# Norming text tokens in the structure tree, gathering them normed, and preparing image tokens for all pairs at once

**Trace summary.** How to read it: one execution, slowest core, us unless ns; L and a number is a source line. 1 busy time by engine, 2 the same in 40 slices (tenths; PEclk the granted TensorE clock), 3 DMA queues, 4 the chain that set the end, 5 groups by cost and what they waited for, 6 DMA issues and landing times.

```text
span 1432.2 us, 40302 instructions
## 1 busy us (share of the span) xinstructions
PE 1268.0 (89%) x14839; PEld 939.1 (66%) x14839; DVE 983.7 (69%) x2271; ACT 745.2 (52%) x1661; POOL 644.8 (45%) x705
## 2 busy tenths in 40 slices
PE   4999749991499999999999999999718999999998
PEld 2777525551367767777777777777517888888887
DVE  5553278787477877778777787778765666666665
ACT  2443222220266666666666666666325666666665
POOL 1232577005268778877788777887300000000000
PEclk9955869995699999999999999999859999999999
DMA  8300011000000000000000000000003333333332
GB/s 101 58 6 4 19 23 24 1 4 2 2 6 6 6 3 4 4 4 4 2 4 4 4 2 4 4 2 0 1 26 110 102 123 101 98 110 118 98 98 69
DMA packets 51712, 48.64 MB, mean 34 GB/s; under 512 B 40624, under 2 KB 46512, under 8 KB 47568
## 3 DMA queue, kind: packets, MB, share of 16 engines
q1 hardware_dynamic: 49616, 45.89, 12.1%
q0 software_dynamic: 2048, 2.10, 0.8%
HBM read 42.81 MB, written 2.98 MB: 32 GB/s over the span
## 4 chain that ended last, share of the span: by engine, by line
PE 80%; DVE 13%; ACT 4%; issue 2%; DMA 1%; POOL 0%; SPq 0%; DVEq 0%; ACTq 0%; POOLq 0%
PE bank L1676 11%; PE bank L1694 11%; PE bank L1544 9%; PE bank L1518 9%; PE bank L1576 5%; PE bank L1532 4%; PE bank L1355 3%; DVE arena L464 3%; PE bank L1559 3%; PE bank L1456 2%; ACT arena L1029 2%; PE bank L1342 1%; PE bank L1322 1%; PE bank L1447 1%; PE bank L1448 1%
## 5 line engine op out<-in xcount | busy, mean ns | idle before, releaser
L1107 ACT ACTIVATE arena<-bank,b_col 128x266 f32<-128x266 f32 x576 | 233.0, 483 | 144.7 <-PE bank L1676 144.6
L595 DVE TENSOR_TENSOR arena<-arena 128x532 f32<-128x532 f32 x256 | 179.2, 710 | 121.8 <-ACT arena L1107 109.4
L1029 ACT ACTIVATE arena<-bank 128x798 f32<-128x798 f32 x192 | 160.6, 837 | 93.2 <-PE bank L1518 92.0
L1518 PE MATMUL bank<-arena 64*128 64x133 f32 x2304 | 180.0, 288 | 10.8 <-ACT arena L1029 10.2
L1676 PE MATMUL bank<-arena,w_both 64*128 64x133 f32 x2304 | 176.3, 291 | 0.9 <-DVE arena L583 0.9
L903 POOL COPY arena<-hn_t 128x133 f32 (+1 forms) x32 | 9.6, 302 | 353.9 <-PE bank L1676 349.8
L1518 PEld LDWEIGHTS bank<-arena 64*128 64x128 f32 x2304 | 145.9, 187 | 33.0 <-ACT arena L1029 15.1
L1694 PE MATMUL bank<-arena,w_s 128*64 128x133 f32 x2304 | 165.3, 283 | 0.0
L1676 PEld LDWEIGHTS bank<-arena,w_both 64*128 64x128 f32 x2304 | 145.0, 189 | 24.4 <-ACT arena L1107 11.7
L464 DVE TENSOR_SCALAR arena<-bank,score_c 128x798 f32<-128x798 f32 (+2 forms) x128 | 103.7, 830 | 75.8 <-PE bank L1544 75.7
L1544 PE MATMUL bank<-arena,mix 64*64 64x399 f32 x1536 | 150.9, 507 | 0.0
(11 more groups left out here) (329 smaller groups left out, 2339.5 us busy)
## 6 DMA issues: line engine op xcount, KB each, us to landing
arena<-gate_table SPq DMA_DIRECT2D x32, 1064.0 KB
arena<-hn_t SPq DMA_DIRECT2D x32, 66.5 KB, 1.8
out_dram<-arena SPq DMA_DIRECT2D x64, 32.0 KB
arena<-in_x_dram SPq DMA_DIRECT2D x1, 1344.0 KB, 15.9
arena<-in_x_dram SPq DMA_DIRECT2D x1, 1328.0 KB, 18.5
w_both<-in_L_ffn_W1p_dram SPq DMA_DIRECT2D x2, 512.0 KB
h_txt<-root_table,arena POOLq DMA_INDIRECT x64, 2.4
out_dram<-arena SPq DMA_DIRECT2D x64, 1.2 KB
```

Source lines behind the costliest of these rows:

```text
L595: nc.vector.tensor_tensor(h, h, gates[par][:, e].unsqueeze(1).to_broadcast([P, 2, 2, N]), ALU.mult).then_inc(ev("weighted"), 1)
L1029: nc.scalar.activation(sq[i % 2][(u + i // 2) % 2], psum[:, 0:2, 0:W], ACT.Square).then_inc(ev("sq_done"), 1)
L1107: nc.scalar.activation(hg[e][:, c].rearrange("p (b n) -> p b n", b=2), psum[:, 2 * (e % 3):2 * (e % 3) + 2, c * N:c * N + N], ACT.Gelu, bi ...
L1518: ins = mm(bank[half.start // D][:, x * N:x * N + N], kbd[u][half].rearrange("p s h k -> p (s h k)")[:, lo:lo + P], q[u][half, b, :], star ...
```

**Old kernel.**

- time, median of 3 runs: 1441.99 us (1433.79 to 1442.0)
- profiled execution: its own time; its span: 1433.96 us; 1432.2 us
- TensorE matmul, busy share of the span: 89%
- VectorE / ScalarE / GpSimd: 69% / 52% / 45%
- granted TensorE clock, 150 to 200 us / 220 to 320 us / 340 to 380 us: 0.70 / 1.00 / 0.50
- chain that ended last: TensorE / VectorE / ScalarE: 80% / 13% / 4%

**Reference program.**

```python
h_img  = gelu(einsum('bnk,kd->bnd', patches, weight) + bias)          # [64, 5, 64]
h = layer_norm(comp_emb[leaf_ids], gamma, beta)                       # [2048, 8, 64]
while h.shape[1] > 1:                                                 # three levels
    cat = concatenate([op_emb[ops], h[:, 0::2], h[:, 1::2]], -1)
    h = layer_norm(cat @ W_bin + b_bin, gamma, beta)
out = h[:, 0][x_txt];  h_txt = where(x_txt > 1, out, 0)               # [64, 128, 64]
h = concatenate([h_img, h_txt], 1)                                    # [64, 133, 64]

x = (h - mean(h)) / sqrt(var(h) + eps)                                # the first norm, per token
q, k, v = split(x @ w_qkv.T + b_qkv)                                  # 8 heads of 8
qgr, kgr = qr(q).Q, qr(k).Q                                           # of [133, 8], per head
# three scores from q.k and qgr.kgr, batch norm, 1x1 convolution, softmax, @ v, @ w_proj.T + b_proj
h = h + attention
h = h + shared_ffn(norm(h)) + top2_of_8_experts(norm(h))
```

**Modification.** In the tree, each root is now also normed without gain and bias (`root_moments`, `root_norm`), and `b_proj` is added to the raw root; both rows, 512 bytes together, go to the table. One gather per sequence brings both. The norm of gathered rows and the text half of the bias add after the gather are gone; the image half of the bias add sits between two gathers. The image tokens are normed once, turned for all pairs, and their queries, keys and Gram are made for all pairs ahead of the first stage; `factorise` adds that Gram to the text one. The first stage turns gathered rows straight from where they land, and its groups are 10, 10, 8 and 4 pairs. `keep_warm` is gone. Events that happen once share four semaphores. `bp_all` is loaded at the start instead of with the later weights.

```diff
@@ SyncE, GpSimd: store, tree, gather
-                    sp.dma_start(root_dram.rearrange("(i u s) d -> i s u d", u=2, s=P)[s - 2], lv_g[2]).then_inc(
-                        ev("roots_stored"), 16)
+                    sp.dma_start(root_dram.rearrange("(i u s) x d -> i s u (x d)", u=2, s=P)[s - 2],
+                                 root_rows.rearrange("p u x d -> p u (x d)")).then_inc(ev("roots_stored"), 16)
...
+                    nc.gpsimd.tensor_tensor(root_rows[:, :, 1, :], root_raw, bp_all[:, :].unsqueeze(1).to_broadcast([P, 2, D]),
+                                            ALU.add).then_inc(ev("roots_ready"), 1)
...
                 nc.gpsimd.indirect_dma_start(
-                    out=h_txt[:, b, :], out_offset=None, in_=root_dram,
+                    out=token_rows[:, b].rearrange("p x d -> p (x d)"), out_offset=None,
+                    in_=root_dram.rearrange("s x d -> s (x d)"),
                     in_offset=bass.IndirectOffsetOnAxis(ap=txt_idx[:, b:b + 1], axis=0)).then_inc(
-                        ev(f"gathered{b // 16}"), 16)
+                        ev(f"gathered{GROUP_OF[b // 2]}"), 16)
+                if b == B - 9:
+                    pool.wait_ge(*once("hn_ready"))
+                    nc.gpsimd.tensor_tensor(h_tok[:, :, :], h_tok[:, :, :],
+                                            bp_all[0:2 * TOK, :].unsqueeze(1).to_broadcast([2 * TOK, PAIRS, D]),
+                                            ALU.add).then_inc(once("h_biased")[0], 1)
...
-            nc.gpsimd.tensor_tensor(h_txt[:, :, :], h_txt[:, :, :], bp_all[:, :].unsqueeze(1).to_broadcast([P, B, D]), ALU.add)
@@ ScalarE, first stage
-                    nc.scalar.activation(st_txt[u], hn_txt[:, bass.ds(2 * s, 2), :], ACT.Identity)
-                    nc.scalar.activation(st_tok[u], hn_tok[:, bass.ds(s, 1), :].to_broadcast([2 * TOK, 2, D]),
-                                         ACT.Identity).then_inc(ev("staged"), 1)
...
+                    act.wait_ge(ev("hs_mm"), s + 1)
+                    nc.scalar.activation(hn_t[:, bass.ds(s, 1), 0:TXT], bank[u][:, 0:TXT].unsqueeze(1),
                                          ACT.Identity).then_inc(ev("hn_t_ready"), 1)
+            def copy_roots(g, lo, hi):
+                act.wait_ge(ev(f"gathered{g}"), 32 * (hi - lo))
+                nc.scalar.activation(h_txt[:, 2 * lo:2 * hi, :], token_rows[:, 2 * lo:2 * hi, 1, :], ACT.Identity).then_inc(
+                    ev("h_copied"), 1)
@@ VectorE: in the tree; the image tokens ahead of the first stage; the first stage
+            def root_moments(s):
+                dve.wait_ge(ev("roots_raw"), s + 2)
+                nc.vector.tensor_reduce(mark[:, 0:1], eps_col[:, :], AX.X, ALU.max)
+                for u in range(2):
+                    ins = nc.vector.bn_stats(root_st[:, u, :], root_raw[:, u, :])
...
+                for u in range(2):
+                    ins = nc.vector.bn_aggr(root_mv[:, u, :], root_st[:, u, :])
+                ins.then_inc(ev("root_moments"), 1)
+            def root_norm(s):
+                dve.wait_ge(ev("root_std"), s + 1)
+                nc.vector.reciprocal(root_inv, root_std).then_inc(ev("root_inv"), 1)
...
+                for u in range(2):
+                    ins = nc.vector.tensor_scalar(root_rows[:, u, 0, :], root_raw[:, u, :], root_mv[:, u, 0:1],
+                                                  root_inv[:, u:u + 1], ALU.subtract, ALU.mult)
+                ins.then_inc(ev("roots_normed"), 1)
...
+            ch.step(nc.vector.tensor_tensor(
+                ytok, bank[5][:, 0:TOK * D].rearrange("p (t h c) -> p h t c", t=TOK, h=H),
+                b_top[:, :].rearrange("p (h c) -> p h c", h=H).unsqueeze(2).to_broadcast([P, H, TOK, HD]), ALU.add))
+            for t in range(TOK):
+                ch.step(nc.vector.tensor_tensor(outer if t else gtok, ytok[:, :, t, :].unsqueeze(3).to_broadcast(shape),
+                                                ytok[:, :, t, :].unsqueeze(2).to_broadcast(shape), ALU.mult))
+                if t:
+                    ch.step(nc.vector.tensor_tensor(gtok, gtok, outer, ALU.add))
...
-                    nc.vector.tensor_copy(hs[u][:, 0:TXT], bank[u][:, 0:TXT])
-                    for b in range(2):
-                        ins = nc.vector.tensor_copy(hs[u][b * D:b * D + D, TXT:N],
-                                                    bank[u][b * D:b * D + D, TXT + b * TOK:TXT + b * TOK + TOK])
...
-                    nc.vector.tensor_tensor(qkt[p1], bank[4 + p1][0:TOK, 0:2 * P].rearrange("p (a b) -> p a b", a=2),
@@ TensorE: the image tokens; the first stage
+            pe.wait_ge(*once("hn_ready"))
+            for t in range(PAIRS):
+                for b in range(2):
+                    ins = mm(bank[4][b * D:b * D + D, 2 * TOK * t:2 * TOK * (t + 1)], hn_tok[:, t, :],
+                             ident[0:2 * TOK, 0:2 * TOK], start=True, stop=True)
+            ins.then_inc(once("tok_turned")[0], 1)
+            pe.wait_ge(*once("top_tok"))
+            for t in range(TOK):
+                for x in range(2):
+                    ins = mm(bank[5][x * D:x * D + D, t * D:t * D + D], top[:, t].rearrange("p a b -> p (a b)"),
+                             wqk_top[:, x, :], start=True, stop=True)
...
-                    pe.transpose(bank[u][:, 0:TXT], st_txt[u].rearrange("p a b -> p (a b)"), ident[:, :])
-                    pe.transpose(bank[u][:, TXT:TXT + 2 * TOK], st_tok[u].rearrange("p a b -> p (a b)"),
-                                 ident[0:2 * TOK, 0:2 * TOK]).then_inc(ev("hs_mm"), 1)
+                    for b in range(2):
+                        ins = mm(bank[u][b * D:b * D + D, 0:TXT], token_rows[:, 2 * s + b, 0, :], ident[:, :],
+                                 start=True, stop=True)
...
-                    mm(bank[2 + p1][:, 0:2 * P], hs[p1][:, 0:TXT], w, start=True, stop=True)
-                    mm(bank[4 + p1][0:TOK, 0:2 * P], hs[p1][:, TXT:N], w, start=True, stop=True).then_inc(ev("qk_mm"), 1)
+                    mm(bank[2 + p1][:, 0:2 * P], hn_t[:, s - 1, 0:TXT],
+                       wqk_pair[:, :, :].rearrange("p a b -> p (a b)"), start=True, stop=True).then_inc(ev("qk_mm"), 1)
...
-            def keep_warm(n):
-                for _ in range(n):
-                    mm(bank[0][:, :], ident[:, :], w1_both[:, 0:2, :].rearrange("p a b -> p (a b)"), start=True, stop=True)
-            for g in range(4):
-                if g == 0:
-                    pe.wait_ge(ev("hn_ready"), 1)
-                keep_warm(10 if g else 6)
-                slots(pe, 8 * g, max(8 * g, 4), 8 * g + 8, PAIRS + 2 if g == 3 else 8 * g + 8, 2, first)
+            for g, (lo, hi) in enumerate(GROUPS):
+                pe.wait_ge(ev(f"gathered{g}"), 32 * (hi - lo))
+                for t in range(lo, PAIRS + 2 if hi == PAIRS else hi):
+                    first(t, t % 2)
@@ end of the file
+GROUPS = ((0, 10), (10, 20), (20, 28), (28, PAIRS))
```

More of the change, by code:

```diff
@@ L215, in build @@
         lv_h = [one([8, D]), one([4, D]), one([2, D])]
-        lv_g = [one([8, D]), one([4, D]), one([2, D])]
+        root_rows = one([2, 2, D])
+        root_raw = one([2, D])
+        root_st = one([2, 6])
+        root_mv = one([2, 2])
+        root_std = one([2])
+        root_inv = one([2])
+        lv_g = [one([8, D]), one([4, D]), root_raw]
         kids1 = one([4, P])
@@ L330, in ev, with once @@
             return E[name]
+        def once(name):
+            for sem_name, names in ONCE:
+                if name in names:
+                    return ev(sem_name), names.index(name) + 1
         LV = [bank[4][:, :].rearrange("p (n d) -> p n d", d=D),
@@ L388, in weights @@
             nc.vector.scalar_tensor_tensor(score_c[:, 1:2], pad_lane[:, :], MASKED, score_c[:, 0:1], ALU.mult,
-                                           ALU.add).then_inc(ev("weights_ready"), 1)
+                                           ALU.add).then_inc(once("weights_ready")[0], 1)
         def factorise(dve, ch):
@@ L517, in attention_dve @@
                 if isinstance(t, int) and t == 0:
-                    dve.wait_ge(ev("h_biased"), 1)
+                    dve.wait_ge(*once("h_biased"))
+                    dve.wait_ge(ev("h_copied"), 4)
                 hp = h_txt[:, bass.ds(2 * t, 2), :]
@@ L708, in stage @@
                     sp.wait_ge(ev("hn_t_ready"), PAIRS)
+                    sp.wait_ge(*once("tok_in"))
                 need(sp, ev("qk_pair_mm"), t - 1)
@@ L718, in _ @@
             sp.wait_ge(ev("gates_stored"), 16)
-            sp.wait_ge(ev("zeros_ready"), 1)
+            sp.wait_ge(*once("zeros_ready"))
             def move(s, u):
@@ L771, in _ @@
             nc.gpsimd.memset(tok_m, 0.0)
-            nc.gpsimd.memset(wp_pair[:, :], 0.0).then_inc(ev("zeros_ready"), 1)
+            nc.gpsimd.memset(wp_pair[:, :], 0.0).then_inc(once("zeros_ready")[0], 1)
             def affine(level, s):
                 shape = [P, 8 >> level, D]
-                first = isinstance(s, int) and s == 0
```

(104 more changed lines are left out.)

240 lines of the change are left out of this document (102 added, 138 removed).

**Predicted.** The prediction took TensorE to bound the first stage through a chain of waits. From 1438 us it took 36 (stage) and 6 (factorisation) and added 3 (tree), giving 1399; it predicted 1398 us, range 1380 to 1422.

**After the run.** New time over old: 0.960, so faster.

The changed kernel takes 1383.38 us (1381.52 to 1385.27, 4 runs) beside 1441.99 us before: ratio 0.960, 95% interval 0.956 to 0.963. The profiled execution took 1382.72 us with a span of 1380.9 us; it lies 51.3 us under the profiled one of before.

| stretch | before | after | difference |
|---|---|---|---|
| start to the image products (load, tree) | 156.1 | 164.1 | +8.0 |
| to the first turn of a pair (image tokens, weights) | 51.1 | 54.6 | +3.5 |
| to pair 0's queries (the first stage) | 113.4 | 59.0 | -54.4 |
| to the turn of the bases (`factorise`) | 53.9 | 43.3 | -10.6 |
| to the end (attention, experts) | 1057.7 | 1059.9 | +2.2 |

The account below looks back on a forecast made before the run.

Parts of the forecast that it names:

- The 36 us for the stage: First stage, pairs through turn, queries, keys and Grams: to run from about 217 to 284 us instead of 320.65, 36 us less.
- the 6 us for `factorise`: Start of the factorisation: the 8.8 us GpSimd bias add leaves, where it ran beside a 10.04 us VectorE product; 6 us back.
- the 3 us for the tree: Tree: the extra norm and sum per step were to give back 3 us of the gain.
- Three stops between the groups: First stage, at each later group: stops of about 9 us while gathered rows are normed, to leave TensorE's path.
- The token halves: Each pair of the first stage: token product (0.52 us) and half of 1.05 us of Grams leave; 1.9 to 2.0 us a pair.
- The work made in one go: Before the first pair: turning the tokens, their queries and nine products for the Gram, about 10 us more.
- The gather: Beside the first stage: one column per 1.31 us, 84 us in all, ending near 255 us; should not bind.
- The rival: First stage: TensorE without warming products stays at low clock, 3.4 us a pair, about 1441 us; no separate chance given.

**Why the prediction was right.**

Forecast were 1398 us (1380 to 1422) and a gain of about 3%; measured were 1383.38 us and 4.0%. The main cause is the first stage, in which each pair of sequences is turned, its queries and keys are made and their Grams. From its first turn to the first attention query it shrank from 113.4 to 59.0 us. That is 54.4 us, where the whole span lost 51.3; the other stretches nearly cancel. 27.9 us of it are stops between groups that are gone, and most of the rest is that a pair takes 1.57 us instead of 2.62.

The sum was 1438 - 36 - 6 + 3. Its first figure is neither the median of before (1441.99 us) nor its profiled time (1433.96 us), and no row gives it. The 36 us for the stage came out as 50.9 (54.4, less 3.5 us by which the first turn is later), the 6 us for `factorise` as 10.6, the 3 us for the tree as 8.0 in the profiles, and 2.2 us in attention had no term. The forecast was 15 us too high, and the measured time lies 3.4 us above the lower end of its range; that it lies inside is partly luck, since the two gains were 20 us larger and tree and attention took back 7.

1. **Three stops between the groups, about 9 us each, go away: right, with half of their cause unnamed.** The forecast put them to the norms of the gathered rows. With the group norms and the later warming products left out of the kernel before, the stage took 85.5 us instead of 113.4. The 27.9 us are the three stops. In that run the pairs still followed each other every 2.63 us. But in each stop of before TensorE worked 8.85 us on warming products and waited only 0.4 to 0.7 us more for the normed rows. By that trace the norms alone would have given back little; the change gained the stops because it dropped both. No run left out one of the two.

2. **The token halves leave each pair: right, the size too small.** The forecast took from TensorE's 2.62 us a product of 0.52 us and half of 1.05 us of Grams, which leaves 1.57 us, and still put the pair at 1.9 to 2.0 us, without saying what fills the rest; it measured 1.57 us. This is the term that was off most: 0.38 us, from the middle of its range, x 32 pairs is 12 us. That the subtraction meets the measured pitch is chance. TensorE alone did a pair in 1.23 us at full clock while it caught up at the start of the stage. After that it waits 0.26 us in each pair for VectorE, whose chain of a bias add, a masked product and two reductions (0.42 + 0.28 + 0.78 us and small gaps) sets the pitch. With the token halves put back and TensorE at full clock a pair took 2.58 us, so they cost 1.01 us a pair, 32 us in all. That run's stage, 83.8 us, was only 24.8 us longer than the changed kernel's, which starts more slowly (next point). So 27.9 us of stops and 24.8 us of token halves, net of that start, make up 52.7 of the 54.4 us.

3. **The work made in one go costs about 10 us ahead of the first pair: about right, in another place.** The first turn came only 3.5 us later after the image products. But the first pairs then waited while VectorE made the token Gram: nine operations of 0.70 us, five products and four adds, kept it until 226.0 us, and TensorE, which had begun at 218.7, stood idle for 4.0 us and then worked at half clock to about 232 us. The stage's 59.0 us hold this start; 32 pairs at 1.57 us are 50. Of the other 9 us about 1.3 are the end of the last pairs, as in the kernel before without its stops (85.5 us for 32 pairs at 2.63). So 3.5 and about 7.5 us make 11.

4. **The gather does not bind: right.** The last gather was issued at 257.8 us, the stage ended at 277.7.

5. **`factorise` gets back 6 us because GpSimd's text add leaves it: right in direction, 10.6 us measured, and the mechanism was misread.** The forecast said that the 8.84 us add ran beside VectorE's 10.04 us product. It had ended 0.3 us before the product began. What ran beside it were the image tokens' add and the key products, which the text add had pushed back on GpSimd's queue. With both adds put back into the changed kernel the stretch took 52.6 us instead of 43.3, and a product that takes 0.40 us alone took 7.87 us beside them. In the changed kernel the key products end at 287.15 and the first large product starts at 287.43. With the adds back, the stalled product, whose two operands both lie in SBUF, ended 0.3 us after GpSimd's first key product, while an add with one operand in PSUM kept its 1.07 us. The Trainium skill, page "SBUF — State Buffer", section "Who interferes with whom", says that a VectorE instruction with two SBUF inputs contends with a GpSimd instruction that reads SBUF, and that the order of issue decides which of the two blocks. The trace agrees on the contention, with 7.87 us for 0.40 us. On the order it agrees only in part: the stalled product started 1.1 us after the image tokens' add (281.71 and 280.63), but it stayed stalled beside the key product too, which started 3.5 us after it (285.17).

6. **The longer tree gives back 3 us: right, though the profiles show 8.0.** TensorE had the full clock in three sets of the tree's products both in the kernel before and in the changed one with GpSimd's adds put back, and there the image products start at 156.1 and 159.0 us: 2.9 us. The rest of the 8.0 us is the time that TensorE spent at half clock in the tree: the changed kernel's own profile has two such sets and not three, and kernels with the same tree reach this point anywhere from 150.7 to 164.1 us. It may also be why the profiled execution of before, at 1433.96 us, lies 8 us under the median of 1441.99; the runs at the median have no trace.

7. **The rival, TensorE at the low clock through the stage without its warming products, did not come true, but it is real.** The changed kernel has the full clock from about 232 us on. With the token halves back and no warming, a pair took 4.37 us at a granted clock of 0.50 from 220 to 340 us, although TensorE was never idle there, and the kernel took 1454.29 us, ratio to before 1.013 (1.005 to 1.020). With 18 warming products ahead of the same pairs the clock held 1.00 and the kernel took 1422.68 us. The forecast's price for it is too high: it gave 3.4 us for a slow pair without token halves, from no row, and the first pairs of the changed kernel, at half clock, took 2.21 us. As an estimate from that, 29 pairs more at 2.21 instead of 1.57 us are 19 us and a time of about 1402 us, not 1441: the low clock alone would have left a gain.

What stays open: the last 2.2 us, in attention and experts, where the granted clock is 0.57 in the first 20 us from the turn of the bases, and before 0.72; no run tried it. And why TensorE got the full clock back in the changed kernel and not with the token halves was not tried further: in both it had stood idle for about 4 us (4.0 and 4.3) for the token Gram and went on at half clock.

**What to carry to other kernels.**

Ask of a pipelined stage both what a step costs and how often the pipeline stops: here 28 us were stops between groups, and 32 us were small operands handled once per step, of which 25 were left after a slower start. When a stop has two causes of the same length, as norms and warming products here, taking out one gains little. When TensorE loses work, add up the other engines' operations of a step before naming the new pitch. An engine off the path can delay another by what it pushes back on its own queue, so compare start and end times of the two and not only which operations stand in the same stage.

**What the hardware showed.**

- TensorE can stay at half clock under full load. From 220 to 340 us of the run with the token halves put back it had 20.00 of every 20 us busy (as the profile models it) and a granted clock of 0.50, after an idle time of 4.3 us. The same products after 17 us of 512-column products ran at 1.00.
- The granted clock in the rows can miss a slow stretch. In the run without group norms it reads 1.00 from 100 to 120 us:

```profile
100.00:120.00 20.00, 20.00 (x208) 15.04 (x205) 8.16 (x19) 7.54 (x17) 4.43 (x6) 1.00 0.01 3
```

  while a 512-column product of the tree takes 616 ns there, and 378 ns at full clock; these are its groups of instructions from 100 to 120 us (from 84 to 100 us they read the same) and, of the kernel before, from 60 to 76 us (busy us, mean ns of one, idle time before):

```profile
L1322 PE MATMUL bank<-arena,ones 16*128 16x512 bf16 x4 | 2.1, 616 | 0.0
```

```profile
L1322 PE MATMUL bank<-arena,ones 16*128 16x512 bf16 x6 | 1.8, 378 | 0.6 <-ACT arena L913 0.6
```

  Here the length of a known matmul is the safer witness: with none of its sets at 0.98 us, that run's tree ended last, at 166.9 us.
